# Softmax attention: the maxima of two PSUM banks in one instruction, and a ring of scores with three banks in place of four

## The chip, the cores and the metric

One Trainium2 chip, 8 cores. Every core runs the same program on its own 8 of the 64 images; the cores exchange nothing. The metric is the device time in microseconds (us) of the slowest core.

## The reference

The input is 64 images of 32 x 32 positions with 32 channels. Six layers follow each other, each added to its input. The change touches the fifth alone, the softmax attention; the sixth, a router over 8 small experts, is woven into the same loops.

```
def _L3_attn_ref(x, W_qkv, b_qkv, W_proj, b_proj):      # x: (64, 1024, 32) after a layer norm
    E = 32; H = 4; D = E // H                            # 4 heads of 8 channels
    qkv = (x @ W_qkv + b_qkv).reshape(b, n, H, D, 3)
    q, k, v = ...
    scores = einsum('bhnd,bhmd->bhnm', q, k) / sqrt(32)  # 1024 x 1024 for each image and head
    att = softmax(scores, axis=-1)
    out = einsum('bhnm,bhmd->bhnd', att, v)
    return out @ W_proj + b_proj
```

## The kernel before, in words

The program runs through three parts: a (convolutions), b (the second attention and expert choice c), and d, which is softmax_attention_and_router_layer (from L1776). Part d begins at about 477 us of the profiled execution and lasts to its end. Only part d is changed.

**Why there are two kinds of scores.** A softmax needs the maximum of every row before it exponentiates. The kernel computes all scores of an image twice. First as S = q k^T with the query on the partitions: TensorE writes a tile of 128 queries x 512 keys into a bank d_p_k (line L2169, `peak`), and VectorE reduces it to one maximum per partition (L2341, tile d_peaks, 128x1 <- 128x512). Two such tiles, r = 1 and r = 0, are two heads of the same queries and lie on the two halves of TensorE's rows, so they form a pair m; an image has 32 pairs (PAIRS), 64 reductions. The maxima are folded into the queries as extra channels. Then the image's scores are computed again, transposed, with the keys on the partitions: TensorE writes 128 keys x 512 queries into a bank d_p_s (L2142, `score`), ScalarE exponentiates it into d_wt (L2033, `weigh`), and TensorE multiplies d_wt by the values into d_p_o (L2157, `add_up`, eight matmuls for four tiles).

**Windows and groups.** Part d is a software pipeline over windows w = -2 to 8. In window w image w+2 is prepared (role "prep"), image w+1 has its maxima taken ("next"), image w has its weights computed and summed ("own"), and image w-1 is projected, routed and given to the experts ("prev"). A window has 16 groups a. In a group TensorE's queue holds, in this order: score 4a, maxima pair 2a (two matmuls), score 4a+1, then extra tiles, score 4a+2, maxima pair 2a+1, score 4a+3, and the `add_up` of group a-1. (In group 0 two scores lead.) Windows 0 to 6 have both own and next; window 7 has own and prev alone, so no maxima; window 8 is the tail, one image's projection and experts with nothing beside it; window -1 has maxima and no weights.

**The extra tiles.** S_MISC and K_MISC (L1626 to L1629) say which extra tiles pass through the banks in which group. Through the ring of scores p_s, between score 4a+1 and score 4a+2: two in group 3 (xlT, attT), one each in groups 4 to 8 (qkv0, qkv1, high, xl4T, route), two each in groups 9 and 10 (experts0 to experts3), one each in groups 11 to 15 (low, k0, k1, q0, q1). ScalarE copies each out (L2029). Through the ring of maxima p_k: o1, proj and o0 in groups 2, 4 and 11.

**The two rings of PSUM banks.** PSUM has eight banks: four for p_s, three for p_k, one for p_o. Items take the banks of a ring in turn. Before TensorE writes item n of the ring p_s it waits until ScalarE has read item n-4:

```
def seat(name):
    wait(pe, s_used, win.s_done(name) - S_BANKS)
    return p_s[win.s[name][1]]
```

and before it writes item n of p_k it waits in free_bank until VectorE has read item n-3 (`- K_BANKS`). `experts` (L2251) takes two seats at once and so begins with the wait for the second:

```
wait(pe, s_used, win.s_done(f"experts{2 * a + 1}") - S_BANKS)
```

TensorE works strictly in its written order, so a wait of one matmul holds everything behind it. Groups in what follows are counted from the start of their score 4a.

Of the kernel before, what the change touches and what calls it, by code (L numbers as in the profile page):

```python
# [463 lines left out]
def wait(eng, semaphore, value):  # L464

    if value > 0:
        eng.wait_ge(semaphore, value)
# [1149 lines left out]
ER = 8  # L1617
QKV = 3 * C
FIRST, LAST = -2, B
S_BANKS, K_BANKS = 4, 3  # L1620
EXPS = 2 * J * H
GROUPS = EXPS // H
PAIRS = J * 2 * 2
# [40 lines left out]
def k_order(w):  # L1664
    on, out = roles(w), []
    for a in range(GROUPS):
        out += [(2 * a, 1), (2 * a, 0)] if "next" in on else []
        out += misc(K_MISC, a, on) + choices(w, a)
        out += [(2 * a + 1, 1), (2 * a + 1, 0)] if "next" in on else []
    return out  # L1670


class Window:
# [3 lines left out]
    def __init__(self, w):  # L1677
        self.w, self.on = w, roles(w)
        self.stores = w >= 2
        self.s0 = sum(len(s_order(roles(v))) for v in range(FIRST, w))  # L1680
        self.k0 = sum(len(k_order(v)) for v in range(FIRST, w))
        self.settled = self.s0 if w <= 0 else self.s0 - 2
        self.s = {name: (n, (self.s0 + n) % S_BANKS) for n, name in enumerate(s_order(self.on))}
        self.k = {name: (n, (self.k0 + n) % K_BANKS) for n, name in enumerate(k_order(w))}

    def image(self, role):
        return self.w + {"prep": 2, "next": 1, "own": 0, "prev": -1}[role]
# [88 lines left out]
def softmax_attention_and_router_layer(nc, t, kept, tokens, choice):  # L1776
# [5 lines left out]
    with ExitStack() as ctx:  # L1782
# [3 lines left out]
        def ps(name, shape, dt=F32):  # L1786
            return ctx.enter_context(nc.psum_tensor("d_" + name, shape, dt))
# [47 lines left out]
        result = sb("result", [P, J, C])  # L1835

        p_s = [ps(f"p_s{k}", [P, HALF]) for k in range(S_BANKS)]
        p_k = [ps(f"p_k{k}", [P, HALF]) for k in range(K_BANKS)]
        p_o = ps("p_o", [P, HALF])


# [276 lines left out]
        def _(pe):  # L2118
# [13 lines left out]
            def body(win):  # L2132
# [13 lines left out]
                def add_up(i, slot, a):  # L2146
# [11 lines left out]
                                        start=(kb == 0), stop=(kb == J - 1), tile_position=(0, 32 * h))  # L2158
                    ins.then_inc(summed, 1)

                def free_bank(name):
                    wait(pe, k_used, win.k_done(name) - K_BANKS)
                    return p_k[win.k[name][1]]

                def peak(m, r):
                    j, g, half = PEAKS[m]
                    slot = win.slot("next")
                    rows = slice(64 * r, 64 * r + 64)
                    pe.matmul(free_bank((m, r))[:, :], qT[rows, slot, g, j * P:(j + 1) * P],  # L2169
                              kT[rows, slot, g, half * HALF:(half + 1) * HALF], start=True, stop=True).then_inc(k_made, 1)  # L2170

                def scores_and_peaks(n, m):

                    if "own" in win.on:
                        score(n)
                    if m == 0:
                        if "own" in win.on:
                            score(n + 1)
                        if "next" in win.on:
                            arrived(s_used, win.settled)  # L2180
                    if "next" in win.on:
                        peak(m, 1)
                        peak(m, 0)
                    if "own" in win.on and m:
                        score(n + 1)

# [143 lines left out]
        def _(dve):  # L2330

            def body(win):
                q, p, o, nx = win.image("prep"), win.image("prev"), win.image("own"), win.image("next")

                def bank(name):
                    dve.wait_ge(k_made, win.k_done(name))
                    return p_k[win.k[name][1]]

                def peak(m):
                    for r in (1, 0):  # L2340
                        dve.tensor_reduce(peaks[:, m, r:r + 1], bank((m, r))[:, :], X, ALU.max).then_inc(k_used, 1)  # L2341

                def shift_most(i, high):
                    wait(dve, shift_made, 2 * i - 1 + high)
# [125 lines left out]
                for m in range(PAIRS):  # L2470
# [53 lines left out]
                        if m == 18:  # L2524
                            split_low()
                    if "next" in win.on and m == PAIRS // 2:
                        dve.wait_ge(k_used, win.k_done((PAIRS // 2 - 1, 0)))
                        shift_most(nx, 0)
                assert n[0] in (0, ROUTE), n[0]

# [72 lines left out]
```

## Time and profile before

| | |
|---|---|
| time, median of 2 runs | 993.31 us (992.82 to 993.8) |
| the profiled execution, its own time | 997.02 us |
| its slowest core (core 3), span | 995.5 us |
| the other cores' spans | 973.5 to 986.1 us |
| TensorE matmul busy | 765.6 us (77%) |
| VectorE busy | 707.8 us (71%) |
| ScalarE busy | 623.9 us (63%) |
| windows 1 to 5 of part d | 52.8 to 53.0 us each |

The busy times are those of the slowest core. The span runs from its first to its last instruction; 1.5 us of the execution's own time lie outside it. The profiled execution is 3.7 us longer than the median.

### The profile page before, as it was taken

The page shows a single profiled execution, that of the slowest core. Times are in us where ns is not written, and L with a number is a line of the kernel's source. Part 1 is how long each engine was busy: PE and PEld are TensorE (multiplying, and loading weights), DVE is VectorE, ACT ScalarE, POOL GpSimd, SP SyncE. Part 2 cuts the span into 40 slices and gives each one's busy share as a digit, 9 for nine tenths or more (in the row PEclk, how much of TensorE's full clock was granted, in tenths as well). Part 3 has the DMA queues.
Part 4 walks back from the last instruction along what each step waited for, and adds up shares of the span by engine and source line. Part 5 has one row for each costly group of instructions (what it writes and reads, how often), then busy time and mean ns, then how long its engine had stood idle before and what let it go on. Part 6 is the DMA issues. An engine that isn't in the chain of part 4 may idle for free.

```text
span 995.5 us, 20811 instructions; the slowest of 8 cores (973.5 to 995.5 us)
## 1 busy us (share of the span) xinstructions
PE 765.6 (77%) x6076; PEld 329.3 (33%) x6076; DVE 707.8 (71%) x1321; ACT 623.9 (63%) x974; POOL 411.7 (41%) x546
## 2 busy tenths in 40 slices
PE   1315637888888898757489899999899999988973
PEld 1212224343443454227234333333333333322220
DVE  6414455789888876763587698989898989888113
ACT  1303205878887887950301688888888887877861
POOL 7411145576777765540421121353534434312231
PEclk9999858999999998976565799999999999999995
DMA  8510211200000000000000000000000000000000
GB/s 234 168 24 10 54 14 19 35 7 6 2 7 1 2 2 1 1 2 1 0 2 0 2 2 1 2 7 1 7 1 7 2 6 2 2 6 1 7 6 5
DMA packets 33646, 16.36 MB, mean 16 GB/s; under 512 B 27827, under 2 KB 30853, under 8 KB 33541
## 3 DMA queue, kind: packets, MB, share of 16 engines
q1 hardware_dynamic: 32675, 14.99, 6.3%
q8 instruction: 56, 0.92, 0.4%
q14 instruction: 49, 0.40, 0.1%
q10 hardware_dynamic: 866, 0.05, 0.1%
HBM read 12.94 MB, written 2.10 MB: 15 GB/s over the span
## 4 chain that ended last, share of the span: by engine, by line
PE 33%; DVE 8%; issue 6%; ACT 3%; POOL 1%; DVEq 0%; POOLq 0%; ACTq 0%
PE d_p_o L2157 10%; PE d_p_s L2142 7%; PE d_p_k L2169 6%; DVE d_peaks L2341 6%; ACT d_wt L2033 2%; PE d_p_s L2258 2%; PE d_p_s L2130 1%; PE d_p_s L2216 1%; PE d_p_s L2206 1%; PE d_p_s L2197 1%; POOL d_rstd L1960 1%; PE d_p_k L848 1%; PE d_p_k L2191 1%; PE d_p_s L2226 1%; ACT d_answers L2029 0%
## 5 line engine op out<-in xcount | busy, mean ns | idle before, releaser
L2341 DVE TENSOR_REDUCE d_peaks<-d_p_k 128x1 f32<-128x512 f32 x512 | 323.2, 683 | 37.0 <-PE d_p_k L2169 34.5
L2033 ACT ACTIVATE d_wt<-d_p_s 128x512 f32<-128x512 f32 x512 | 277.2, 612 | 57.5 <-PE d_p_s L2142 56.2
L2169 PE MATMUL d_p_k<-d_kT,d_qT 64*128 64x512 bf16 x512 | 176.4, 403 | 30.0 <-DVE d_peaks L2341 25.3
L2142 PE MATMUL d_p_s<-d_qT,d_kT 64*128 64x512 bf16 x512 | 163.3, 384 | 1.1
L1136 ACT ACTIVATE b_wt<-b_sq 128x2048 f32<-128x2048 f32 (+3 forms) x96 | 140.0, 1482 | 9.5 <-PE b_p_o L1218 9.2
L2157 PE MATMUL d_p_o<-d_wt,d_v_pad 128*32 128x512 f32 x1024 | 137.2, 608 | 3.9 <-ACT d_o_sb L2038 3.3
L1044 POOL TENSOR_TENSOR b_sq<-b_sq 128x1024 f32<-128x1024 f32 (+1 forms) x64 | 109.9, 1738 | 52.0 <-DVE b_sq L1383 52.0
L1120 ACT ACTIVATE b_sq<-b_p_s 128x1024 f32<-128x1024 f32 (+2 forms) x128 | 95.1, 758 | 43.3 <-PE b_p_s L1205 41.9
L1383 DVE TENSOR_TENSOR b_sq<-b_p_s,bc_tri 128x1024 f32<-128x1024 f32 (+1 forms) x64 | 68.5, 1087 | 28.3 <-PE b_p_s L1205 27.7
L1218 PE MATMUL b_p_o<-b_wt,b_v_pad 128*32 128x512 f32 (+3 forms) x768 | 86.8, 526 | 0.4 <-ACT b_wt L1136 0.4
L2142 PEld LDWEIGHTS d_p_s<-d_qT,d_kT 64*128 64x128 bf16 x512 | 39.7, 93 | 135.9 <-issue 124.7
L1205 PE MATMUL b_p_s<-b_qT,b_kT 64*128 64x512 bf16 (+3 forms) x384 | 63.6, 342 | 26.6 <-DVE b_sq L1383 25.3
L1953 POOL TENSOR_TENSOR d_square<-d_centred 128x256 f32<-128x256 f32 x16 | 9.8, 612 | 155.5 <-DVE d_centred L2354 155.5
L1881 POOL TENSOR_TENSOR d_answers<-d_answers,d_mix 128x2048 f32<-128x2048 f32 x7 | 25.5, 3639 | 108.8 <-DVE d_mix L2451 108.8
L2169 PEld LDWEIGHTS d_p_k<-d_kT,d_qT 64*128 64x128 bf16 x512 | 40.6, 94 | 86.9 <-issue 83.6
L1205 PEld LDWEIGHTS b_p_s<-b_qT,b_kT 64*128 64x128 bf16 x384 | 18.3, 93 | 103.0 <-issue 100.0
L2029 ACT ACTIVATE d_qT<-d_p_s 128x1024 bf16<-128x1024 bf16 x32 | 33.1, 1041 | 15.7 <-PE d_p_s L2226 15.7
L1273 PE MATMUL b_p_m<-b_qkv,bc_rel 128*128 128x224 f32 (+7 forms) x240 | 41.9, 320 | 0.0
L325 ACT ACTIVATE a_hid_diag<-a_pre 32x256 f32<-32x256 f32 x32 | 13.2, 414 | 45.5 <-DVE a_pre L236 45.2
L1050 POOL TENSOR_SCALAR_AFFINE_SELECT b_sq<-b_sq 128x256 f32<-128x256 f32 x64 | 28.1, 447 | 30.1 <-ACT b_sq L1120 29.2
L397 PE MATMUL a_p<-a_hid_diag,a_w 128*32 128x32 f32 x512 | 10.0, 242 | 38.7 <-issue 38.7
L1273 PEld LDWEIGHTS b_p_m<-b_qkv,bc_rel 128*128 128x128 f32 x240 | 35.9, 196 | 5.5 <-issue 3.8
(311 smaller groups left out, 1208.2 us busy)
## 6 DMA issues: line engine op xcount, KB each, us to landing
a_w<-in_L_conv_W SPq DMA_DIRECT2D x16, 512.0 KB, 13.5
a_xt<-in_x SPq DMA_DIRECT2D x4, 256.0 KB, 5.4
t<-a_rows SPq DMA_DIRECT2D x4, 256.0 KB, 3.0
b_x_in<-t SPq DMA_DIRECT2D x8, 128.0 KB, 2.7
out<-d_result SPq DMA_DIRECT2D x8, 128.0 KB, 2.3
bc_hankel<-pos_ext SPq DMA_DIRECT2D x1, 512.0 KB, 3.9
c_w<-in_L_ffn_weight SPq DMA_DIRECT2D x1, 264.0 KB
a_b<-in_L_conv_b SPq DMA_DIRECT2D x2, 128.0 KB, 7.2
```

The costliest lines, as they stand in the source:

```text
L1044: pool.tensor_tensor(at, at, at, ALU.mult).then_inc(pool_squared, 1)
L1120: act.activation(sq[:, n % SQ_RING, :, 0:m], p_s[n % 2][:, :, 0:m], ACT.Square).then_inc(act_squared, 1)
L1136: act.activation(wt[:, to:to + 2, :, 0:m], sq[:, of:of + 2, :, 0:m], ACT.Silu, scale=1.0 / D).then_inc(weighed, 2)
L1205: pe.matmul(p_s[n % 2][:, r, 0:m], kT[rows, u, g, kb * P:(kb + 1) * P], qT[rows, u, g, q0:q0 + m], start=True, stop=True).then_inc(scored, 1)
L1218: ins = pe.matmul(p_o[qc][32 * h:32 * h + 32, q0 - qc * HALF:q0 - qc * HALF + m], v_pad[:, place, kb, h, :], wt[:, (2 * a + h // 2) % RING ...
L1273: ins = pe.matmul(at[:, n0 * C:(n0 + count) * C], rel[:, x0:x0 + P], v[:, m0:m0 + count, :].rearrange("p j c -> p (j c)"), start=(d == 0), ...
L1383: dve.tensor_tensor(sq[:, n % SQ_RING, :, 0:m], p_s[n % 2][:, :, 0:m], tri[:, 0:m].rearrange("p (r m) -> p r m", r=1).broadcast_to([P, 2, m]),
L2033: act.activation(wt[:, n % RING, :], tile(n)[:, :], ACT.Exp, scale=SCALE).then_inc(s_used, 1)
L2142: pe.matmul(seat(n)[:, :], kT[rows, win.slot("own"), h // 2, kb * P:(kb + 1) * P], qT[rows, win.slot("own"), h // 2, qc * HALF:(qc + 1) * ...
L2157: ins = pe.matmul(p_o[32 * h:32 * h + 32, :], v_pad[:, slot, kb, h, :], wt[:, (H * a + h) % RING, :], start=(kb == 0), stop=(kb == J - 1), ...
L2169: pe.matmul(free_bank((m, r))[:, :], qT[rows, slot, g, j * P:(j + 1) * P], kT[rows, slot, g, half * HALF:(half + 1) * HALF], start=True, s ...
L2341: dve.tensor_reduce(peaks[:, m, r:r + 1], bank((m, r))[:, :], X, ALU.max).then_inc(k_used, 1)
```

## The change

The ring of scores p_s has three banks in place of four. The bank set free goes to the maxima: p_k becomes two slots of two banks each (K_SLOTS = 2). Both matmuls of a pair write into the two banks of one slot, the second of them carries the semaphore, and one instruction takes the maximum of each bank, 128x2 <- 128x1024, in place of two of 128x1 <- 128x512. An extra tile in the ring p_k takes a whole slot and uses its first bank. The matmuls themselves, their order and all extra tiles stay.

```
-S_BANKS, K_BANKS = 4, 3
+S_BANKS, K_SLOTS = 3, 2
...
-        out += [(2 * a, 1), (2 * a, 0)] if "next" in on else []
+        out += [2 * a] if "next" in on else []
         out += misc(K_MISC, a, on) + choices(w, a)
-        out += [(2 * a + 1, 1), (2 * a + 1, 0)] if "next" in on else []
+        out += [2 * a + 1] if "next" in on else []
...
-        p_k = [ps(f"p_k{k}", [P, HALF]) for k in range(K_BANKS)]
+        p_k = [ps(f"p_k{k}", [P, 2, HALF]) for k in range(K_SLOTS)]
...
+                def free_slot(name):
+                    wait(pe, k_used, win.k_done(name) - K_SLOTS)
+                    return p_k[win.k[name][1]]
                 def free_bank(name):
-                    wait(pe, k_used, win.k_done(name) - K_BANKS)
-                    return p_k[win.k[name][1]]
+                    return free_slot(name)[:, 0, :]
                 def peak(m, r):
...
-                    pe.matmul(free_bank((m, r))[:, :], qT[rows, slot, g, j * P:(j + 1) * P],
-                              kT[...], start=True, stop=True).then_inc(k_made, 1)
+                    at = free_slot(m) if r else p_k[win.k[m][1]]
+                    return pe.matmul(at[:, r, :], qT[rows, slot, g, j * P:(j + 1) * P],
+                                     kT[...], start=True, stop=True)
...
                         peak(m, 1)
-                        peak(m, 0)
+                        peak(m, 0).then_inc(k_made, 1)
...
                 def peak(m):
-                    for r in (1, 0):
-                        dve.tensor_reduce(peaks[:, m, r:r + 1], bank((m, r))[:, :], X, ALU.max).then_inc(k_used, 1)
+                    dve.tensor_reduce(peaks[:, m, :], slot_of(m)[:, :, :], X, ALU.max).then_inc(k_used, 1)
...
-                        dve.wait_ge(k_used, win.k_done((PAIRS // 2 - 1, 0)))
+                        dve.wait_ge(k_used, win.k_done(PAIRS // 2 - 1))
```

## Rows read from the trace of the kernel before

**Rows 1.** Busy time by window: us, then PE, PEld, DVE, ACT, POOL, granted clock.

```profile
496.00:555.30 59.30, 50.22 (x178) 22.45 (x177) 44.44 (x83) 10.56 (x14) 8.82 (x18) 0.59 0.00 1
...
713.40:766.40 53.00, 49.00 (x347) 16.75 (x346) 47.63 (x99) 44.30 (x84) 21.77 (x31) 1.00 0.02 4
...
923.00:963.00 40.00, 36.35 (x232) 10.32 (x230) 6.39 (x25) 36.96 (x75) 11.36 (x12) 1.00 0.03 4
```

**Rows 2.** The chain by line, of 713 to 767 us, then of 749 to 757.

```profile
by line: PE d_p_o L2157 20.4%; PE d_p_s L2142 14.9%; DVE d_peaks L2341 13.1%; PE d_p_k L2169 10.9%; issue 10.4%; ACT d_wt L2033 4.7%; PE d_p_s L2258 3.9%; PE d_p_s L2130 3.2%; PE d_p_s L2206 2.4%; PE d_p_s L2216 2.0%; PE d_p_s L2197 1.8%; D
...
by line: DVE d_peaks L2341 51.6%; issue 23.4%; DVE d_rank L2442 6.7%; DVE d_above L2439 3.4%; DVE d_share L2363 3.4%; DVE d_above L2438 2.9%; DVE d_col L2447 2.9%; DVE d_mix L2445 1.8%; PE d_p_k L2191 1.6%; DVE d_col L2450 1.5%; DVEq L2412 
```

**Rows 3.** Costliest groups: busy and mean of one; idle before, and its releaser.

```profile
L2341 DVE TENSOR_REDUCE d_peaks<-d_p_k 128x1 f32<-128x512 f32 x512 | 323.2, 683 | 37.0 <-PE d_p_k L2169 34.5
...
L2169 PE MATMUL d_p_k<-d_kT,d_qT 64*128 64x512 bf16 x512 | 176.4, 403 | 30.0 <-DVE d_peaks L2341 25.3
```

**Rows 4.** VectorE groups by form, of instructions over 1024 elements per partition.

```profile
L1383 DVE TENSOR_TENSOR b_sq<-b_p_s,bc_tri 128x1024 f32<-128x1024 f32 x32 | 38.8, 1221 | 10.7 <-PE b_p_s L1205 10.7
...
L880 DVE TENSOR_REDUCE c_peak<-bias_whole 64x1 f32<-64x1024 f32 x2 | 2.4, 1211 | 0.2
```

**Rows 5.** Timeline (start us, us from first to last), four reductions back to back.

```profile
756.54 2.48 DVE L2341 TENSOR_REDUCE d_peaks<-d_p_k 128x1 f32<-128x512 f32 x4
```

**Rows 6.** Timeline of group 14 of window 3 and the next group's start.

```profile
758.80 0.39 PE L2142 MATMUL d_p_s<-d_qT,d_kT 64*128 64x512 bf16 x1
...
759.28 1.08 ACT L2033 ACTIVATE d_wt<-d_p_s 128x512 f32<-128x512 f32 x2 [0.40 <-PE d_p_s L2142]
...
759.89 0.64 PE L2169 MATMUL d_p_k<-d_kT,d_qT 64*128 64x512 bf16 x2
...
760.59 1.06 PE L2157 MATMUL d_p_o<-d_wt,d_v_pad 128*32 128x512 f32 x8
...
761.59 0.39 PE L2142 MATMUL d_p_s<-d_qT,d_kT 64*128 64x512 bf16 x1
```

**Rows 7.** Chain of window 7, group 3 (start us, us): exponential, score after it.

```profile
930.52 0.61 ACT d_wt L2033
...
931.26 0.37 PE d_p_s L2142
```

**Rows 8.** Timeline of window 7: sums, and first scores of groups 8, 9, 13, 14.

```profile
926.81 1.07 PE L2157 MATMUL d_p_o<-d_wt,d_v_pad 128*32 128x512 f32 x8 [1.21 <-ACT d_o_sb L2038]
...
942.22 0.39 PE L2142 MATMUL d_p_s<-d_qT,d_kT 64*128 64x512 bf16 x2
...
944.75 0.39 PE L2142 MATMUL d_p_s<-d_qT,d_kT 64*128 64x512 bf16 x2
...
956.62 1.10 PE L2142 MATMUL d_p_s<-d_qT,d_kT 64*128 64x512 bf16 x4
...
958.65 1.03 PE L2142 MATMUL d_p_s<-d_qT,d_kT 64*128 64x512 bf16 x4
...
961.65 1.07 PE L2157 MATMUL d_p_o<-d_wt,d_v_pad 128*32 128x512 f32 x8
...
963.30 1.06 PE L2157 MATMUL d_p_o<-d_wt,d_v_pad 128*32 128x512 f32 x8 [0.59 <-ACT d_wt L2033]
```

**Rows 9.** Timeline of the experts' groups 9 and 10 of window 3.

```profile
740.14 0.39 PE L2142 MATMUL d_p_s<-d_qT,d_kT 64*128 64x512 bf16 x1
...
740.67 0.61 PE L2130 MATMUL d_p_s<-dc_bias,dc_ones 96*128 96x512 bf16 x2
...
742.43 1.09 ACT L2029 ACTIVATE d_answers<-d_p_s 128x512 f32<-128x512 f32 x2 [0.23 <-PE d_p_s L2258]
...
743.70 0.39 PE L2142 MATMUL d_p_s<-d_qT,d_kT 64*128 64x512 bf16 x1
...
744.88 0.59 PE L2130 MATMUL d_p_s<-dc_bias,dc_ones 96*128 96x512 bf16 x2 [0.57 <-ACT d_wt L2033]
...
747.89 0.39 PE L2142 MATMUL d_p_s<-d_qT,d_kT 64*128 64x512 bf16 x1
```

More of the change, by code:

```diff
@@ L1683, in __init__ @@
         self.s = {name: (n, (self.s0 + n) % S_BANKS) for n, name in enumerate(s_order(self.on))}
-        self.k = {name: (n, (self.k0 + n) % K_BANKS) for n, name in enumerate(k_order(w))}
+        self.k = {name: (n, (self.k0 + n) % K_SLOTS) for n, name in enumerate(k_order(w))}
     def image(self, role):
@@ L2168, in peak @@
                     rows = slice(64 * r, 64 * r + 64)
-                    pe.matmul(free_bank((m, r))[:, :], qT[rows, slot, g, j * P:(j + 1) * P],
-                              kT[rows, slot, g, half * HALF:(half + 1) * HALF], start=True, stop=True).then_inc(k_made, 1)
+                    at = free_slot(m) if r else p_k[win.k[m][1]]
+                    return pe.matmul(at[:, r, :], qT[rows, slot, g, j * P:(j + 1) * P],
+                                     kT[rows, slot, g, half * HALF:(half + 1) * HALF], start=True, stop=True)
                 def scores_and_peaks(n, m):
@@ L2333, in body, with slot_of, bank @@
                 q, p, o, nx = win.image("prep"), win.image("prev"), win.image("own"), win.image("next")
-                def bank(name):
+                def slot_of(name):
                     dve.wait_ge(k_made, win.k_done(name))
                     return p_k[win.k[name][1]]
+                def bank(name):
+                    return slot_of(name)[:, 0, :]
                 def peak(m):
-                    for r in (1, 0):
-                        dve.tensor_reduce(peaks[:, m, r:r + 1], bank((m, r))[:, :], X, ALU.max).then_inc(k_used, 1)
+                    dve.tensor_reduce(peaks[:, m, :], slot_of(m)[:, :, :], X, ALU.max).then_inc(k_used, 1)
                 def shift_most(i, high):
```

## The prediction

> **What bounds the kernel now.** I read the busy times by window first, because the page's shares mix stages. In a full window (53.0 us, five of them alike) TensorE is busy 49.0 us, VectorE 47.6, ScalarE 44.3, all of it at a granted clock of 1.00 [rows 1]; none of the three has room to spare, so the chain must say who decides. The chain of that window is mostly TensorE: sums, scores and maxima tiles, with VectorE's maxima on it for 13.1% of 54 us, some 7 us. Most of those 7 us lie where VectorE also works for the router: of 749 to 757 us the maxima are 51.6% of the chain [rows 2]. In the costliest groups the two engines wait for each other: VectorE 34.5 us for maxima tiles, TensorE 25.3 us for VectorE before writing one [rows 3]. In window 7 there are no maxima, and TensorE and ScalarE run 36.4 and 37.0 of 40.0 us [rows 1].
>
> So the change makes an engine cheaper that decides a seventh of a window, and takes a bank from the ring that couples the two others. I price both.
>
> **The maxima.** Four reductions back to back span 2.48 us, of which the last is 0.68 us long from its start [rows 3, 5]: the first three take 0.60 each and a pair costs VectorE 1.20 to 1.24. The new form, 128x2 from 128x1024 in PSUM, is not in the trace. Nearest are a reduction over 64x1024 from SBUF, 1211 ns, and a two-input operation over 128x1024 from PSUM, 1221 ns [rows 4]. Started back to back each hides some 0.07 of its length, as the old ones do (0.68 against 0.61), so a pair costs about 1.15: 0.09 less, or 23 us of VectorE's time over 256 pairs. On the chain is only its share: 7 us a window at 0.09 in 1.24 is 0.5 us. As bounds, the pair is not cheaper than its elements (nothing is skipped), so at most 0.15 is saved (2 x 683 - 1217 ns), 0.85 us a window; at worst crossing into a second bank costs as much as the second instruction did, and nothing is gained. I take 0.5, by the reduction's own row.
>
> VectorE: DVE Perf Modes in the Trainium skill (section on the TRN2 errata) gives 120 cycles plus one per element from PSUM at 0.96 GHz. An estimate by that is 125 ns saved per pair, and the term would be 0.7 us in place of 0.5.
>
> **The coupling of maxima.** Before, the second matmul of a pair waits until half of the pair before it is reduced; after, both wait only for the pair two back. The first matmul of a pair waits for the same as before. The extra tiles o1, proj and o0 take a slot, and wait for the same pair as before. In the other direction, VectorE now starts a pair only after its second matmul, 0.25 us later (two of them span 0.64 with 0.37 to 0.39 each [rows 6]), which costs only where VectorE is idle anyway. Of TensorE's 25.3 us of waits, spread over nine windows [rows 3], 2.8 us fall on a window; I count 0.8 of them as gained where the chain passes (groups 0 to 2, 5 and 11 to 13) and none elsewhere, because there the next bound takes over. Bounds: 0 and 2.8. Together 1.3 us a window are gained.
>
> **The ring of scores.** One bank fewer moves the wait ahead of each score by one item. The last score of a group decides, since the sums stand behind it in TensorE's queue, and behind them the next group. The trace has all the latencies. A score reaches ScalarE 0.48 us after its start (758.80 to 759.28), the next exponential follows 0.49 later (1.08 for two, 0.60 for one) [rows 6], an exponential's start to the start of the score that waits for it is 0.74 (930.52 to 931.26) [rows 7], the last score leads the sums by 0.30, and the sums last 1.00 before the next group (760.59 to 761.59) [rows 6].
>
> With three banks and no extra tile, the last score waits for the group's first exponential: 0.48 + 0.74 + 0.30 + 1.00 = 2.52 us is the least a group can take. With one extra tile it waits for the second: 3.01. With two: 3.01 + about 0.3 for a copy, at experts more (below). With four banks each of these bounds belongs to a group with one tile more, and that can be checked in window 7: group 8 (one tile, four banks) takes 944.75 - 942.22 = 2.53 us, where group 13 (no tile) takes 2.03 [rows 8]. That is the price of one bank, shown by the kernel before.
>
> *A full window.* Group 14 takes 2.79 us [rows 6]; four of its kind (6, 8, 14, 15) rise to 3.01, and group 3 rises by as much or a little more: 5 x 0.22 = 1.1. Group 7 is already there. Groups 4 and 5 have long projections ahead of the last score, groups 0 to 2 and 11 to 13 are held longer by VectorE than 3.01 or 2.52: nothing.
>
> *The experts, groups 9 and 10.* The two matmul pairs ask for the second seat first. Now in group 9 they start 0.53 after the group's start; with three banks they wait for its first exponential, 0.48 + 0.74 = 1.22. Then their copy starts 1.76 after them (740.67 to 742.43) [rows 9], ends its hold 0.74 later, and now the last score must wait for that copy: 1.22 + 1.76 + 0.74 = 3.72, sums at 4.0, next group at 5.0 us. Before it is 743.70 - 740.14 = 3.56, and 4.19 in group 10, where the start already waits 0.57 for ScalarE [rows 9]. After, group 10 is 5.0 as well. Loss: 1.44 + 0.81 = 2.25 us. This is the largest term, and it is two waits in a row, of which only the second is new in group 10.
>
> A full window so loses 1.1 + 2.25 and gains 1.3: +2.0 us. Five of them: +10. Window 6 has no qkv, k or q tiles, so only groups 3, 6 and 8 rise: 0.65 + 2.25 - 1.3 - 0.3 (its last groups, now 2.8, may fall towards 2.52) = +1.3. Window 0 has no experts and three groups that rise: 0.65 - 1.3 = -0.6. Window -1 is bound by VectorE: 32 pairs at 0.09 is 2.9, of which I take half for its late starts behind other work: -1.5.
>
> *Window 7.* From the sums that end group 1 to those that end group 15 are 961.65 - 926.81 = 34.84 us for 14 groups [rows 8]. After: eight groups without a tile at 2.52, four with one (3, 6, 7, 8) at 3.01, two at 5.0: 42.2. The very last sums follow after 1.65 us (to 963.30) [rows 8] and would after some 1.2, since ScalarE is no longer behind. Loss +6.9 us. No cover is left here: ScalarE, which hid TensorE's latency with 1.9 us of exponentials in a 2.0 us group, idles.
>
> *The tail.* The third and fourth expert tiles wait for the first copy, at most 1 us later; the router's steps on VectorE end later than the copies do, so nothing.
>
> Sum: 10 + 1.3 - 0.6 - 1.5 + 6.9 = +16 us. On the profiled execution's 997.0 that is 1013, a rise of 1.6%; on the median 993.3 it is 1009 us, which I predict.
>
> **The rivals.**
>
> *The maxima win.* If VectorE's time set most groups' ends, 23 us of it and the 25 us of TensorE's waits [rows 3] would come back against 16 lost by the ring's bounds: 965 to 970 us. It needs VectorE on the chain in over half of a window; it is there in a seventh [rows 2]. Against it too: window 7 has nothing to give back. Chance 0.06.
>
> *The coupling pays more.* VectorE no longer falls behind, so its stretches shorten by the full 2.8 us a window and the ring's loss is partly cover (the losses fall in groups where VectorE catches up, groups 9 and 10 just before its worst stretch). A full window then comes out even, and window 7 and the experts of window 6 remain: 995 to 1001 us. Chance 0.16.
>
> *The clock falls.* In groups 9 and 10 TensorE would idle a third of the time, in window 7 a fifth. If its granted clock fell to 1.2 GHz in the expert groups, some 4 us of matmuls there would double, seven times: +28 on top, 1037 us, slower by over 4%. It decides from the point at which such idling suffices for the chip. For it: in window -1, where VectorE is in charge and TensorE waits for it, the clock was 0.59 [rows 1]. Against it: a wait of 1.21 us for ScalarE ahead of 926.81 left the clock of that window at 1.00 [rows 1, 8]. Chance 0.13. TensorE: Matmul & The Clock Gate in the Trainium skill (section on psum-queue depth-cycling) tells of a kernel in which cycling through PSUM banks left TensorE short idle times and its clock went up and down; by that rule this rival's time would come out, and the 1.00 in both windows above speaks against it so far.
>
> *It does not do what it says.* The instruction over two banks costs 1.24 or more. The maxima's 0.5 a window and window -1's 1.5 are lost: 1014 us. Chance 0.10.
>
> **How the numbers follow.** My forecast as it stands has 0.55 (1003 to 1016 with its terms' bounds). The range takes in most of the case where the coupling pays and a part of the clock's: 999 to 1021 us. A measurement of this kernel tells about 2% from no change, so the line is at 1013 us: slower holds a third of my forecast's chance, most of the fourth rival and the clock's, 0.35; faster is the first rival, 0.06; within is 0.59.
>
> **What would show it.** In the changed kernel's profile: maxima of 128x2 from 128x1024 at 1.2 us each, 256 of them. The TensorE waits for VectorE ahead of maxima tiles mostly gone. New TensorE waits for ScalarE's exponentials ahead of scores, 1.2 to 1.7 us after a group's start. Groups 14 at 3.0 us, groups 9 and 10 at 5.0, a full window at 55.0, and window 7's plain groups at 2.5 in place of 2.0. I am wrong if the experts' groups stay under 4.5 us (then the copy is not what the last score waits for), if a full window does not grow (then the coupling was the real bound), or if the granted clock drops below 1.00 in windows 1 to 7.

## The result, and the profile after

The changed kernel takes 1007.25 us (median of 11 runs, 1000.72 to 1019.4), the kernel before 991.04 us in the runs beside it (10 runs, 984.23 to 997.75). The ratio is 1.0163, with a 95% interval of 1.0119 to 1.0208: slower by 1.2 to 2.1%. Forecast were 1009 us and a rise of 1.6%. The profiled execution took 1015.14 us, with a span of 1013.6 us on its slowest core. One of the 11 runs (1019.4 us) fell in a slower state that some executions of any program on all eight cores show; the ratio leaves it out.

First the costliest groups of the page, in the columns of [rows 3]:

```profile
L2347 DVE TENSOR_REDUCE d_peaks<-d_p_k 128x2 f32<-128x1024 f32 x256 | 307.2, 1220 | 61.8 <-PE d_p_k L2173 58.1
...
L2142 PE MATMUL d_p_s<-d_qT,d_kT 64*128 64x512 bf16 x512 | 163.9, 380 | 15.7 <-ACT d_wt L2033 7.1
L2173 PE MATMUL d_p_k<-d_kT,d_qT 64*128 64x512 bf16 x512 | 137.3, 404 | 26.8 <-DVE d_peaks L2347 22.2
```

The reader sees three things. The new instruction costs 1220 ns, so 16 us of busy time are gone (323.2 to 307.2), and VectorE's wait for its tiles has grown by more than that, from 34.5 to 58.1 us. TensorE's wait for VectorE has hardly moved: 25.3 to 22.2 us. And scores now wait for exponentials (L2142, 7.1 us behind `d_wt`).

Busy time by window, in the columns of [rows 1], of full window 3 and of window 7:

```profile
716.30:771.20 54.90, 49.58 (x351) 16.39 (x352) 45.61 (x66) 44.50 (x85) 21.59 (x32) 1.00 0.02 4
938.00:981.00 43.00, 34.68 (x214) 10.04 (x218) 6.27 (x24) 33.41 (x67) 10.81 (x8) 1.00 0.01 1
```

TensorE does the same work in a longer time, at the same granted clock of 1.00. The chain by line of 716 to 771 us says who decides: VectorE's maxima have fallen from 13.1% [rows 2] to 5.5%, and ScalarE's exponentials have risen from 4.7 to 6.4%, scores from 14.9 to 20.3%, sums from 20.4 to 23.5%.

```profile
by line: PE d_p_o L2157 23.5%; PE d_p_s L2142 20.3%; PE d_p_k L2173 9.9%; issue 9.8%; ACT d_wt L2033 6.4%; DVE d_peaks L2347 5.5%; PE d_p_s L2220 4.2%; PE d_p_s L2262 4.0%; PE d_p_s L2130 3.2%; PE d_p_s L2210 2.4%; ACT d_answers L2029 2.2%;
```

For totals I use the first and last start that a tile's view gives for a group of instructions: maxima matmuls, then sums, of the changed kernel.

```profile
L2173 PE MATMUL d_p_k<-d_kT,d_qT x512: 372/376/632, 499.0 to 931.6; 64*128 64x512 bf16 x171
...
L2157 PE MATMUL d_p_o<-d_wt,d_v_pad x1024: 588/593/1062, 559.0 to 982.4; 128*32 128x512 f32 x171
```

From the first maxima matmul to the last sums: 982.4 - 499.0 = 483.4 us. Before it was 963.8 - 495.9 = 467.9. So 15.5 us of the loss lie in this part. Of the 18.1 us between the two spans 3.1 more lie ahead of it, where the two kernels are alike and the slowest core is another one, and the part behind it is 0.5 shorter. Below, this stretch is called "attention". A window's length is taken from its group 1 sums to the next window's.

| us | before | after | change | forecast |
|---|---|---|---|---|
| window -1 (first maxima matmul to first sums) | 64.9 | 60.0 | -4.9 | -1.5 |
| window 0 | 50.6 | 50.2 | -0.4 | -0.6 |
| a full window, mean of 1 to 5 | 52.84 | 55.08 | +2.24 | +2.0 |
| window 6 | 51.3 | 53.5 | +2.2 | +1.3 |
| window 7, groups 2 to 15 | 34.84 | 42.70 | +7.9 | +7.4 |

On the eight cores of each execution a full window agrees within 0.02 us and window 7 within 0.03, so these two rows are firm. Window -1 takes 63.9 to 64.9 us by core before and 58.9 to 60.7 after, window 0 50.4 to 50.6 and 50.2 to 51.3: there the change is -4.2 and +0.3 us in the mean of the cores.

Three groups show the mechanism. Group 14 of window 3, to be read against [rows 6] (start us, us, then what; in brackets the idle time before and its releaser):

```profile
763.61 0.39 PE L2142 MATMUL d_p_s<-d_qT,d_kT 64*128 64x512 bf16 x1
...
764.09 1.08 ACT L2033 ACTIVATE d_wt<-d_p_s 128x512 f32<-128x512 f32 x2 [0.29 <-PE d_p_s L2142]
...
765.32 0.37 PE L2142 MATMUL d_p_s<-d_qT,d_kT 64*128 64x512 bf16 x1
...
765.62 1.06 PE L2157 MATMUL d_p_o<-d_wt,d_v_pad 128*32 128x512 f32 x8
...
766.62 0.39 PE L2142 MATMUL d_p_s<-d_qT,d_kT 64*128 64x512 bf16 x1
```

The last score starts at 765.32, that is 0.48 + 0.49 + 0.74 = 1.71 us after the group, the sums 0.30 later, the next group 1.00 after that: 3.01 us, as worked out. Group 9, against [rows 9]:

```profile
743.29 0.39 PE L2142 MATMUL d_p_s<-d_qT,d_kT 64*128 64x512 bf16 x1
...
743.77 1.08 ACT L2033 ACTIVATE d_wt<-d_p_s 128x512 f32<-128x512 f32 x2 [0.72 <-PE d_p_s L2142]
...
744.73 0.59 PE L2130 MATMUL d_p_s<-dc_bias,dc_ones 96*128 96x512 bf16 x2 [0.83 <-ACT d_wt L2033]
...
746.47 1.08 ACT L2029 ACTIVATE d_answers<-d_p_s 128x512 f32<-128x512 f32 x2 [1.12 <-PE d_p_s L2262]
...
747.21 0.37 PE L2142 MATMUL d_p_s<-d_qT,d_kT 64*128 64x512 bf16 x1 [0.41 <-ACT d_answers L2029]
...
748.51 0.39 PE L2142 MATMUL d_p_s<-d_qT,d_kT 64*128 64x512 bf16 x1
```

Both waits in a row stand in the brackets: 0.83 us for the exponential ahead of the experts' bias, 0.41 for the first copy ahead of the last score. The group takes 748.51 - 743.29 = 5.22 us, forecast 5.0. Last, a plain group of window 7, against [rows 8]:

```profile
976.71 0.60 PE L2142 MATMUL d_p_s<-d_qT,d_kT 64*128 64x512 bf16 x3
...
977.94 0.37 PE L2142 MATMUL d_p_s<-d_qT,d_kT 64*128 64x512 bf16 x1 [0.62 <-ACT d_wt L2033]
...
979.24 0.60 PE L2142 MATMUL d_p_s<-d_qT,d_kT 64*128 64x512 bf16 x3
```

Four scores no longer fit: three start together, the fourth 1.23 us after the first (0.48 + 0.74 forecast), and the group takes 2.53 us in place of 2.03.

### The profile page after: what moved, and what is told of

Same layout as the page of the kernel before. It is cut to its first block, busy times and chain, and to the rows that moved or that the text cites. A ratio compares the mean times of both kernels' runs of the same rounds, so it can differ in the third digit from the quotient of the medians.

```text
span 1013.6 us, 20045 instructions; the slowest of 8 cores (990.0 to 1013.6 us)
## 1 busy us (share of the span) xinstructions
PE 762.5 (75%) x6076; PEld 326.0 (32%) x6076; DVE 692.9 (68%) x1065; ACT 626.3 (62%) x974; POOL 411.8 (41%) x546
## 4 chain that ended last, share of the span: by engine, by line
PE 34%; DVE 7%; issue 5%; ACT 5%; POOL 1%; DVEq 0%; POOLq 0%; ACTq 0%
PE d_p_o L2157 11%; PE d_p_s L2142 9%; DVE d_peaks L2347 4%; PE d_p_k L2173 4%; ACT d_wt L2033 3%; PE d_p_s L2220 2%; PE d_p_s L2262 2%; PE d_p_s L2130 1%; PE d_p_s L2210 1%; ACT d_answers L2029 1%; PE d_p_s L2230 1%; PE d_p_s L2201 1%; PE d_p_k L848 1%; POOL d_rstd L1960 1%; PE d_p_k L2195 1%
## 5 line engine op out<-in xcount | busy, mean ns | idle before, releaser
L2347 DVE TENSOR_REDUCE d_peaks<-d_p_k 128x2 f32<-128x1024 f32 x256 | 307.2, 1220 | 61.8 <-PE d_p_k L2173 58.1
L2142 PE MATMUL d_p_s<-d_qT,d_kT 64*128 64x512 bf16 x512 | 163.9, 380 | 15.7 <-ACT d_wt L2033 7.1
L2173 PE MATMUL d_p_k<-d_kT,d_qT 64*128 64x512 bf16 x512 | 137.3, 404 | 26.8 <-DVE d_peaks L2347 22.2
L2142 PEld LDWEIGHTS d_p_s<-d_qT,d_kT 64*128 64x128 bf16 x512 | 40.0, 93 | 170.2 <-issue 164.6
L2173 PEld LDWEIGHTS d_p_k<-d_kT,d_qT 64*128 64x128 bf16 x512 | 31.2, 95 | 57.8 <-issue 55.7
```

Of the source, the lines that this page charges most:

```text
L2142: pe.matmul(seat(n)[:, :], kT[rows, win.slot("own"), h // 2, kb * P:(kb + 1) * P], qT[rows, win.slot("own"), h // 2, qc * HALF:(qc + 1) * ...
L2173: return pe.matmul(at[:, r, :], qT[rows, slot, g, j * P:(j + 1) * P], kT[rows, slot, g, half * HALF:(half + 1) * HALF], start=True, stop=True)
L2347: dve.tensor_reduce(peaks[:, m, :], slot_of(m)[:, :, :], X, ALU.max).then_inc(k_used, 1)
```

## The experiments

Nine kernels ran, each beside the kernel before on the same chip; three chips in all, so the ratios compare and the times do not. The table gives ratio and interval, the attention stretch (467.9 us before) and a full window (52.84 before), the last two from one profiled execution each, on its slowest core. A full window agrees over the eight cores of an execution within 0.04 us in every kernel, so differences of 0.1 us between full windows are clear; the attention stretch differs by up to 4.2 us between cores.

| kernel | ratio | 95% | attention | full window |
|---|---|---|---|---|
| the change | 1.0163 | 1.0119 to 1.0208 | 483.4 | 55.08 |
| ring3_only | 1.0348 | 1.0306 to 1.0389 | 499.7 | 56.90 |
| ring3_k4 | 1.0102 | 1.0047 to 1.0157 | 480.7 | 54.68 |
| slot_two_instr | 1.0299 | 1.0268 to 1.0330 | 491.1 | 55.74 |
| k4_merged | 1.0226 | 1.0188 to 1.0265 | 488.1 | 55.39 |
| seats_apart | 1.0105 | 1.0048 to 1.0163 | 475.7 | 54.07 |
| experts_in_k | 0.9946 | 0.9915 to 0.9977 | 462.6 | 51.92 |
| experts_in_k_w7 | 0.9896 | 0.9846 to 0.9947 | 457.5 | 51.92 |
| k4_experts_w7 | 0.9892 | 0.9851 to 0.9932 | 455.3 | 51.61 |
| k4_merged_experts_w7 | 0.9969 | 0.9941 to 0.9996 | 461.8 | 52.39 |

**The ring alone (ring3_only).** The kernel before with one bank of scores fewer; the freed bank stays unused.

```
-S_BANKS, K_BANKS = 4, 3
+S_BANKS, K_BANKS = 3, 3
```

> The kernel before with one number changed: the ring of scores has 3 banks in place of 4, the maxima keep their ring of 3 single banks and their 512 instructions; one bank of PSUM lies idle. My theory says that this alone carries the loss and is larger than the whole change's: plain groups of window 7 at 2.52 us, groups with one extra tile at 3.01, groups 9 and 10 at 5.2, a full window at 56 to 57 us (52.9 before, 55.1 in the changed kernel), the time 2.5 to 3.5% over before. Rival: the loss came from VectorE starting a pair only when both matmuls are done and from extra tiles taking a whole slot; then this kernel stays within 0.5% of before and a full window under 54 us.

Measured: a full window of 56.90 us, +4.06, and 31.8 us more of attention. TensorE now waits ahead of scores, as in the changed kernel, and ahead of maxima tiles as long as in the kernel before (24.3 us for 25.3):

```profile
L2169 PE MATMUL d_p_k<-d_kT,d_qT 64*128 64x512 bf16 x512 | 171.8, 403 | 28.5 <-DVE d_peaks L2341 24.3
L2142 PE MATMUL d_p_s<-d_qT,d_kT 64*128 64x512 bf16 x512 | 168.4, 383 | 14.3 <-ACT d_answers L2029 6.1
```

Groups 9 and 10 take 5.22 to 5.26 us and the plain groups of window 7 take 2.52, as in the changed kernel. The price of the ring is thus shown by itself, and it is larger than the change's whole loss: the rest of the change gives back 1.82 us a window.

**A fourth bank of maxima in place of the slots (ring3_k4).** Everything of the kernel before but the banks: each score of the maxima keeps a bank and an instruction of its own.

```
-S_BANKS, K_BANKS = 4, 3
+S_BANKS, K_BANKS = 3, 4
```

> Ring of scores with 3 banks, and the bank set free given to the maxima as a fourth single bank: 512 instructions over 128x512 as before. It separates the looser ring of maxima from the instruction over two banks. My theory: the looser ring gives most of the changed kernel's gains, a full window at 55.3 to 55.8 us, the time 1.8 to 2.5% over before, and what is left to the changed kernel (about 0.5%) is the instruction's 0.09 us per pair where VectorE decides. Rival, that the instruction over two banks carries the gain: a full window at 56.5 us or more, as with the ring of scores alone.

Measured: 54.68 and 1.0% over before, both below what I expected (55.3 to 55.8, 1.8 to 2.5%), and a full window 0.4 under the changed kernel; it is 54.67 or 54.68 on all eight cores, the changed kernel's 55.08 or 55.09. The two ratios' intervals overlap. The fourth bank alone gives back 2.22 us a window. In the costliest groups of this kernel TensorE's wait for VectorE is halved, 12.2 us, where the slots of the changed kernel leave 22.2:

```profile
L2341 DVE TENSOR_REDUCE d_peaks<-d_p_k 128x1 f32<-128x512 f32 x512 | 321.3, 682 | 46.3 <-PE d_p_k L2169 45.2
...
L2169 PE MATMUL d_p_k<-d_kT,d_qT 64*128 64x512 bf16 x512 | 163.6, 401 | 15.0 <-DVE d_peaks L2341 12.2
```

So all that the change gives back, and more, is room in the ring of maxima. Pairing loses some of it. Where, a timeline tells. Group 2 holds the extra tile o1 (the transposes). In the changed kernel (window 3):

```profile
720.68 0.39 PE L2142 MATMUL d_p_s<-d_qT,d_kT 64*128 64x512 bf16 x1
...
721.55 0.63 PE L2195 MATMUL d_p_k<-dc_ident,d_o_sb 128*128 128x128 f32 x4 [0.27 <-DVE d_peaks L2347]
...
722.76 0.39 PE L2173 MATMUL d_p_k<-d_kT,d_qT 64*128 64x512 bf16 x2 [0.26 <-DVE d_peaks L2347]
...
723.27 1.07 PE L2157 MATMUL d_p_o<-d_wt,d_v_pad 128*32 128x512 f32 x8
```

and with four single banks (window 3 too):

```profile
709.22 0.39 PE L2142 MATMUL d_p_s<-d_qT,d_kT 64*128 64x512 bf16 x1
...
709.77 0.64 PE L2191 MATMUL d_p_k<-dc_ident,d_o_sb 128*128 128x128 f32 x4
...
710.97 0.37 PE L2169 MATMUL d_p_k<-d_kT,d_qT 64*128 64x512 bf16 x1 [0.23 <-DVE d_peaks L2341]
...
711.39 1.07 PE L2157 MATMUL d_p_o<-d_wt,d_v_pad 128*32 128x512 f32 x8
```

The extra tile starts 0.87 us after the group with the slots and waits for a reduction; with single banks it starts after 0.55 and waits for nothing. The sums follow after 2.59 and 2.17 us. A tile of one bank takes a slot of two, so the slots hold fewer tiles than the four banks do: that was my reading, and k4_merged below tests it.

The same kernel shows something that the changed kernel escaped. Its window 7 has the groups of the changed kernel's, 42.70 us from sums to sums on six cores. On cores 5 and 7 it takes 46.6: right after the first of the two experts' groups the granted clock falls to 0.50, which is TensorE's lower level (1.2 GHz in place of 2.4), for 10.3 us, and the next two groups take 7.66 and 3.97 us in place of 5.22 and 2.53. Core 5, in the columns of [rows 1], and the second group's products, which take 1.13 us at 1.00:

```profile
941.20:951.50 10.30, 9.74 (x32) 2.21 (x32) 2.64 (x12) 4.51 (x9) 0.00 (x0) 0.50 0.00 0
...
942.29 2.08 PE L2258 MATMUL d_p_s<-dc_w_expert,d_xl4T 64*128 64x512 f32 x4
```

**Slots, but two instructions (slot_two_instr).** The changed kernel, its one instruction split in two of 128x512, and the slot freed after the second.

```
-dve.tensor_reduce(peaks[:, m, :], slot_of(m)[:, :, :], X, ALU.max).then_inc(k_used, 1)
+for r in (1, 0):
+    ins = dve.tensor_reduce(peaks[:, m, r:r + 1], slot_of(m)[:, r, :], X, ALU.max)
+ins.then_inc(k_used, 1)
```

> The changed kernel with its slots of two banks as they are, but VectorE takes the maxima of a slot in two instructions over 128x512 once both matmuls are done, and frees the slot after the second. It measures what the one instruction is worth by itself. My prediction's term, 0.09 us per pair where VectorE decides: a full window at 55.3 to 55.8 us (55.1 in the changed kernel) and 0.2 to 0.6% more time. Rival: TensorE and the ring of scores decide nearly everywhere; then a full window stays within 0.15 us of 55.1.

Measured: 55.74, inside the range, but 1.3% more time than the changed kernel by the ratios, where I expected 0.2 to 0.6; of that the attention stretch accounts for 7.7 us or 0.8%. The instruction itself, with the slot freed that much earlier, is worth 0.66 us a window, and in window -1, where VectorE is in charge, 2.4 us (62.4 against 60.0 in the mean of the cores). TensorE's wait for VectorE ahead of maxima tiles is 27.1 us, more than before the change (25.3) and more than with the one instruction (22.2):

```profile
L2173 PE MATMUL d_p_k<-d_kT,d_qT 64*128 64x512 bf16 x512 | 135.9, 401 | 31.2 <-DVE d_peaks L2348 27.1
```

Against four single banks with the same instructions the slots cost 55.74 - 54.68 = 1.06 us a window. That completes the account of a full window: ring +4.06, fourth bank -2.22, started and freed by pairs +1.06, one instruction for two -0.66: +2.24. (It goes one way through the steps; another order could share them out a little differently.)

**Merged where two banks are neighbours (k4_merged).** Four single banks; one instruction takes a pair whose two banks lie side by side (190 pairs), two instructions take the others. In either case VectorE starts only when both matmuls are done, and the pair's two matmuls are in the other order.

```
+b = win.k[(m, 0)][1]
+bank((m, 1))                   (the wait for the pair's second matmul)
+if b + 1 < K_BANKS:
+    dve.tensor_reduce(peaks[:, m, :], p_ks[:, b:b + 2, :], X, ALU.max).then_inc(k_used, 2)
+else: (two of 128x512, each freeing its bank)
```

> Ring of scores with 3 banks and four single banks for the maxima, as in the run that came to 54.7 us for a full window; but where a pair's two banks lie side by side, one instruction takes both maxima. Extra tiles take one bank, not a slot of two. Theory that extra tiles taking a whole slot cost the changed kernel groups 2 and 11 (3.7 and 3.6 us there, 3.3 and 3.1 with four single banks): here groups 2 and 11 take 3.1 to 3.4 us and a full window 54.2 to 54.6 us, a little under the one with single reductions. Rival: it is the later release of a whole pair that costs there; then groups 2 and 11 take 3.5 us or more and a full window 54.9 us or more.

Measured: 55.39 us, worse than the same banks without merging (54.68), so the expectation failed and its rival stands. Groups 2 and 11 take 3.61 and 3.55 us in the mean of windows 1 to 5, for 3.28 and 3.11 with single reductions and 3.69 and 3.61 in the changed kernel. Here the extra tiles take one bank each, so the coupling of pairs makes these groups late without any slot of two. The page:

```profile
L2344 DVE TENSOR_REDUCE d_peaks<-d_p_k 128x2 f32<-128x1024 f32 x190 | 229.8, 1221 | 44.1 <-PE d_p_k L2170 41.8
...
L2170 PE MATMUL d_p_k<-d_kT,d_qT 64*128 64x512 bf16 x512 | 146.2, 400 | 27.8 <-DVE d_peaks L2344 17.7
```

VectorE is busy for less (698.4 us over the span, 706.1 in ring3_k4), and TensorE waits 17.7 us for the merged form alone where it waited 12.2 us in all. Two banks come free at the end of 1.22 us in place of one of them 0.6 us earlier, and VectorE starts only when both are written. Together these cost more than the saving, even with no slots; which of the two costs how much no run separates.

**The seats of the experts one after the other (seats_apart).** In the changed kernel the experts' two banks are asked for first, and both biases and both products follow. Here each seat has its bias and product before the next is asked for.

```
-wait(pe, s_used, win.s_done(f"experts{2 * a + 1}") - S_BANKS)
-banks = [seat(f"experts{2 * a + b}") for b in range(2)]
-for b in range(2):
-    biased(banks[b][:, :], "experts", 0, 2 * ER * C)
 for b in range(2):
+    bank = seat(f"experts{2 * a + b}")
+    biased(bank[:, :], "experts", 0, 2 * ER * C)
```

> The changed kernel, but the two expert tiles of a group take their seats one after the other: bias and matmul of the first, then the wait for the second seat, its bias and matmul. The first starts 0.54 us after the group's start in place of 1.44; in exchange the two matmuls, which ran side by side on the two halves of TensorE's rows, run one after the other and take about 1 us longer in all. My theory, two waits in a row (for the second seat, then for the first copy): both go away behind the matmuls, groups 9 and 10 take 4.5 to 4.8 us in place of 5.22, a full window 53.9 to 54.4 in place of 55.1, the time 0.6 to 1.0% less than the changed kernel's. Rival: the seat's wait is hidden behind something else (ScalarE's copy of the sums stands in the same place); then the groups stay at 5.2 us or get longer by the matmuls' 1 us.

Measured: groups 9 and 10 fall from 5.22 to 4.71 and 4.72, a full window from 55.08 to 54.07, both as expected. By the ratios the time is 0.6% less, the lower edge of what I expected: of the 7.7 us that attention is shorter, 2.3 are lost again in window 8, where the experts run with nothing beside them (from the last sums to the end 31.2 us in the changed kernel, 33.5 here). Its group 9 in window 3:

```profile
729.55 0.39 PE L2142 MATMUL d_p_s<-d_qT,d_kT 64*128 64x512 bf16 x1
...
730.09 0.39 PE L2130 MATMUL d_p_s<-dc_bias,dc_ones 96*128 96x512 bf16 x1
...
731.63 0.60 ACT L2029 ACTIVATE d_answers<-d_p_s 128x512 f32<-128x512 f32 x1
...
732.32 0.59 PE L2260 MATMUL d_p_s<-dc_w_expert,d_xl4T 64*128 64x512 f32 x1
...
732.96 0.38 PE L2142 MATMUL d_p_s<-d_qT,d_kT 64*128 64x512 bf16 x1
...
734.27 0.39 PE L2142 MATMUL d_p_s<-d_qT,d_kT 64*128 64x512 bf16 x1
```

The first bias starts 0.54 us after the group, not 1.44, and the first copy after 2.08, not 3.18. That copy ends at 732.23, and the last score starts 0.73 us later, at 732.96, where a score that waits for it starts 0.14 later. So here the last score no longer waits for the copy: TensorE's own queue, with the experts' last product at 732.32, holds it. Both waits are gone, as expected, and what is left is the products' time.

**The experts out of the ring of scores (experts_in_k).** The changed kernel, with the expert tiles in one slot of the maxima's ring, both halves read by one instruction of ScalarE.

```
-      9: ("experts0", "experts1"), 10: ("experts2", "experts3"),     (ring of scores)
+K_MISC = {2: ("o1",), 4: ("proj",), 9: ("expertsA",), 10: ("expertsB",), 11: ("o0",)}
+act.activation(answers[:, 4 * x:4 * x + 4, :]..., p_k[slot][:, :, :]..., ACT.Copy).then_inc(e_used, 1)
```

> The changed kernel, but the four expert tiles leave the ring of scores: two of them share one slot of two banks in the ring of maxima, and ScalarE copies both in one instruction over 128x1024. Everything is computed. My theory, in which the last score of groups 9 and 10 waits for the first expert copy and the expert matmuls for the group's first exponential: these groups fall from 5.2 to 3.5 to 3.7 us, a full window from 55.1 to 51.5 to 52.3, window 7 from 42.7 to about 39.5, the time to 0.4 to 1.2% under before. Rival: these groups are long for the matmuls and copies themselves; then they stay over 4.5 us and the time stays within 0.3% of the changed kernel, 1.3% or more over before. A second rival: VectorE, which catches up in these groups, takes the gain back in groups 11 to 13; then a full window stays over 53.5 us.

Measured: 985.59 us against 991.06, a full window of 51.92, groups 9 and 10 at 3.60 and 3.70. Window 3, group 9:

```profile
730.83 0.39 PE L2155 MATMUL d_p_s<-d_qT,d_kT 64*128 64x512 bf16 x1
...
731.37 0.61 PE L2143 MATMUL d_p_k<-dc_bias,dc_ones 96*128 96x512 bf16 x2
...
733.13 0.37 PE L2155 MATMUL d_p_s<-d_qT,d_kT 64*128 64x512 bf16 x1
...
734.43 0.39 PE L2155 MATMUL d_p_s<-d_qT,d_kT 64*128 64x512 bf16 x1
```

The biases no longer wait and the last score starts 2.30 us after the group in place of 3.92. With this repair the changed kernel is faster than the kernel before, by 0.2 to 0.9%. It does two things at once, the other ring and one copy in place of two; k4_experts_w7 below keeps the single copies and its groups 9 and 10 take 3.56 and 3.78 us, so for these groups the ring is what counts.

**And a fourth bank of scores where there are no maxima (experts_in_k_w7).** In windows 7 and 8 one half of an idle slot joins the ring of scores.

```
+p_s.append(p_k[1][:, 0, :])
+self.s = {name: (n, (n + 3) % 4 if self.alone else (self.s0 + n) % S_BANKS) ...}
+wait(pe, s_used, win.s_done(name) - 4)     # windows 7 and 8
```

> As the one before, and in windows 7 and 8, which have no maxima, one bank of the second slot joins the ring of scores, so that it has 4 banks there. My theory: plain groups of window 7 go back from 2.52 to 2.0 us and the 14 groups from sums to sums from 39.5 to about 33.5 us, another 0.6% of the time: 1.0 to 1.8% under before. Rival: ScalarE or the matmuls set these groups by now; then window 7 gains under 2 us.

Measured: 981.77 us. The plain groups of window 7 are back at 1.96 to 2.03 us, and the window goes from 39.5 to 35.2 us, not to the 33.5 that I expected. The trace says why: at its start the granted clock falls to 0.50 for 3.4 us, on all eight cores.

```profile
912.00:915.40 3.40, 3.38 (x14) 1.04 (x14) 0.00 (x0) 1.56 (x4) 0.00 (x0) 0.50 0.03 3
```

The last kernel below shows the price: its window 7 has the same lengths group by group within 0.05 us but for groups 1 and 2, and takes 33.7 us on the six cores on which the clock stayed at 1.00 and 35.3 on the two on which it fell.

**The same with four single banks (k4_experts_w7).** ring3_k4, with the four expert tiles in banks of the maxima's ring and a fourth bank of scores in windows 7 and 8.

```
+S_BANKS, K_BANKS = 3, 4
+K_MISC = {2: ("o1",), 4: ("proj",), 9: ("experts0", "experts1"), 10: ("experts2", "experts3"), 11: ("o0",)}
+p_s.append(p_k[3])     # windows 7 and 8
```

> A version meant to beat both: ring of scores 3, four single banks for the maxima with 512 single reductions, the four expert tiles in the ring of maxima as single tiles copied by ScalarE, and four banks for scores in windows 7 and 8. By the sums of the runs so far, a full window at 54.7 - 3.2 = 51.5 us and the time 1.2 to 1.9% under before. Rival: the expert tiles as two items fill the ring of four, the maxima pair behind them waits for their copies, and groups 9 and 10 take over 4 us; then a full window is at 52.5 us or more and the time 0.5% or less under before.

Measured: 979.93 us against 988.54, ratio 0.9892, the shortest attention stretch (455.3) and full window (51.61) of all; the time is 1.1% under before, just short of the 1.2 to 1.9 that was expected. Its clock too falls for 3.4 us at the start of window 7, on all cores. A plain group of its window 7:

```profile
943.70 0.39 PE L2168 MATMUL d_p_k<-d_qT,d_kT 64*128 64x512 bf16 x1
943.70 1.10 PE L2168 MATMUL d_p_s<-d_qT,d_kT 64*128 64x512 bf16 x3
944.74 1.06 PE L2183 MATMUL d_p_o<-d_wt,d_v_pad 128*32 128x512 f32 x8
...
945.73 0.39 PE L2168 MATMUL d_p_k<-d_qT,d_kT 64*128 64x512 bf16 x1
```

Four scores run together again, one of them in a bank that belonged to the maxima, and the group takes 2.03 us.

**The same with merging (k4_merged_experts_w7).** The edit of k4_merged on top of it.

> The same with one instruction for a pair where its two banks lie side by side. If the instruction is worth anything once the rings are loose, a full window is 0.2 to 0.5 us shorter than without it and the time 0.1 to 0.4% less; if not, the two agree within the intervals.

Measured: 984.6 us, ratio 0.9969, a full window of 52.39. Merging costs 0.8 us a window here (0.7 without the experts' move), and 6.5 us of attention. It neither gained once the experts were out of the way nor agreed with the kernel without it: the intervals lie apart, so both branches of the expectation failed. One instruction over two banks paid only inside the slots, where the pair is coupled anyway.

## Why the prediction was right, and where its steps were not

**The total and what drives it: right.** The wait for exponentials that three banks bring was worked out from latencies of the trace before, and the groups came out as worked out: 2.52 for a plain group of window 7, 3.01 with one tile, two waits in a row at the experts. ring3_only shows that the ring makes this loss, seats_apart and experts_in_k that the experts' part of it comes from the seats. The total is closer than its terms, though, and that part is luck. Within the attention stretch the five full windows lost 11.2 us (forecast 10), window 6 2.2 (1.3), window 7 to the last sums 7.4 (6.9), window 0 -0.4 (-0.6) and window -1 -4.9 (-1.5): 15.5 for 16, because window -1 gave back what the others cost more.

**The experts' term: too small, 5.22 for 5.0 us.** I let the biases start 0.74 us after the start of the exponential that they wait for, like a score. They start 0.96 after it (743.77 to 744.73): a score follows an exponential's end by 0.14, these by 0.36. The trace before had it already, in a row that [rows 9] left out: the exponential ahead of the bias at 744.88 (two of them from 743.40, 1.09 us) ended at 744.49, 0.39 earlier. What makes the difference stands in the last section.

**A full window: two errors that cancel.** By the runs the ring costs 4.06 us where I had 3.35, and the rest gives back 1.82 where I had 1.3. Group by group, in the mean of windows 1 to 5: groups 9 and 10 rose by 1.66 and 1.04 us (forecast 1.44 and 0.81), group 3 by 0.34, groups 6, 8, 14 and 15 by 0.20 to 0.22 as forecast. Groups 2, 4 and 11, which I had down as no loss, rose by 0.30, 0.05 and 0.11, and group 7 stayed, as forecast. The losses are some 4.4 us and the gains, in groups 0, 1, 5, 12 and 13, some 2.2. The sum, +2.24, is close to +2.0 for that reason and no better one.

**The coupling of maxima: this step failed.** I took the extra tiles to "wait for the same pair as before" and priced the slots at a gain of 0.8 us, as if the looser wait of a pair's second matmul were all that changed. The runs split it: a fourth bank gives 2.22 us, the pairing takes 1.06 away again, so 1.16 are left. TensorE's waits ahead of maxima tiles are not mostly gone, they are 22.2 us of 25.3; the late start after the second matmul and the late release after the whole pair keep them, as k4_merged shows for the two together. I had priced that at nothing, since it costs only where VectorE is idle; it also costs where TensorE waits for the bank. And one reading of the waits was wrong: behind an extra tile the first matmul of the next pair does not wait for the same as before. With three single banks it waited for the first half of the pair ahead, with two slots it waits for all of it. Group 2 shows that wait (722.76, 0.26 us).

**One instruction for two: the length right, the gain partly by luck.** It takes 1220 ns and gives 0.66 us a window for 0.5 forecast, 2.4 us in window -1. But back to back a pair now takes 1.13 us in place of 2 x 0.60, so 0.07 is saved and not 0.09: I had taken half of 2.48 us for an old pair, which counts the tail of the last reduction. (The 1217 ns in the bound stand in no row; the rows have 1211 and 1221.) 0.66 us at 0.07 a pair is, by an estimate, nine pairs of a window's 32, where the forecast had 7 us or between five and six pairs on the chain. The Trainium skill (DVE Perf Modes, the section on the TRN2 errata) made the term 0.7 by its fixed cost and one cycle per element. Its 0.7 meets the 0.66 by a saving of 125 ns a pair that the trace does not show back to back.

**Window -1: mis-sized, -4.9 for -1.5.** I took half of the instruction's saving and nothing for the ring. There VectorE is in charge, so the whole of it counts (2.4 us by slot_two_instr, 2.9 as I had the whole), and so does the room: ring3_k4, with no merging, is at 60.7 us against 64.2 in the mean of the cores. Window 7 was 7.9 for 7.4 us, by the experts' two groups at 5.22.

**The rivals.** The maxima did not win (that rival's own terms add up to some 961 us, not 965 to 970), and the coupling did not bring a full window out even; the new form does what it says.

**The clock: it did not fall here, and that was not safe.** In the changed kernel's profiled execution the granted clock stayed at 1.00 in windows 1 to 7 on all eight cores, also where TensorE was busy for only 34.68 of 43.00 us and waited 0.83 and 0.41 us inside one group. But this rival's step is real: ring3_k4, with the same window 7, lost the higher clock behind the first experts' group on two cores of eight. There it cost 3.9 us, as much as the rival had for one window (4 us, seven times). The argument that I held against it does not hold either. In k4_experts_w7 the same wait of 1.21 us for ScalarE stands ahead of the same sums, and then the granted clock falls:

```profile
913.54 1.25 PE L2183 MATMUL d_p_o<-d_wt,d_v_pad 128*32 128x512 f32 x8 [1.21 <-ACT d_o_sb L2049]
...
914.30:917.70 3.40, 3.40 (x18) 1.12 (x16) 0.55 (x2) 1.79 (x4) 0.00 (x0) 0.50 0.00 0
```

The rule weighed there (the Trainium skill, TensorE: Matmul & The Clock Gate, the section on psum-queue depth-cycling) has the clock go up and down in a kernel that cycles through PSUM banks with short idle times. The changed kernel's trace does not agree with it, ring3_k4's does on two cores. The kernel before has such a fall too, of 3.4 us in window 6 on three of its cores. What decides between cores, with the same groups in the same order, is open: no run takes it apart.

## What to carry to other kernels

Price a bank of a ring by the latency from a tile's start to the start of the tile that takes its place, and look for the one item that everything else stands behind; a stretch of the trace with one tile more shows what a ring with one bank less will do. Two things that are started and released together hold their room longer: one instruction in place of two must save more than that, and here it did not where the banks could be freed singly. Look at the granted clock of every core and not of the slowest alone before calling a stretch safe: here one kernel differed from core to core. Before taking a bank from a ring, move out of it the tiles that hold a bank longest; here that turned a loss of 1.6% into a gain of 0.5%, and with a bank lent to the scores while there are no maxima, of 1.0%.

## What the hardware showed that I had not expected

A reduction over two PSUM banks takes 1220 ns, next to 1211 for as many elements per partition from SBUF [rows 4]: beside that row crossing into the second bank costs nothing that can be seen. Two of them back to back span 2.35 us, so the second starts 1.13 after the first:

```profile
717.60 2.35 DVE L2347 TENSOR_REDUCE d_peaks<-d_p_k 128x2 f32<-128x1024 f32 x2
```

The release of a waiting matmul by an exponential's end has two sizes here: 0.14 us for a score, 0.36 for the experts' bias. Both have a load of weights some 0.03 us ahead of them, so that is not it. The program is: it asks for the second seat, then for the first and for the second again, so three wait instructions stand ahead of the bias and one ahead of a score. Between the exponential's end (744.37 in group 9, 977.80 in window 7) and the matmul the trace has:

```profile
L467 PEldq EVENT_SEMAPHORE  x3: 51/51/51, 744.4 to 744.6; - x3
...
L467 PEldq EVENT_SEMAPHORE  x1: 51/51/51, 977.8 to 977.8; - x1
```

They stand 0.11 us apart, so the two waits more make 0.21 of the difference of 0.22. Two of the three are for a seat already known to be free, and each costs 0.11 us where TensorE is on the chain; no run left them out.
